# Another order of the routing's pieces in an attention step, in three iterations, with the experts' one-hot sums on Pool

## The chip, the cores and the metric

The kernel runs on one core of a Trainium2 chip. The metric is the device time of one execution in microseconds (us); the time given for a kernel is the median of several runs. A core has five engines that run their own instruction streams and meet at semaphores: TensorE (PE, matrix products and transposes), VectorE (DVE), ScalarE (ACT), GpSimd (POOL) and SyncE (SP, which here only issues DMAs).

## The reference, cut to what matters

One transformer layer: attention over 512 tokens and 64 context tokens in 8 batches, then a layer of 64 experts of which each token takes its 3 best, with room for 128 tokens an expert.

```
x = x + attention(layernorm(x), ctx)          # [8, 512, 256], 16 heads of 16; causal plus cross attention, y @ Wp + bp
xf = layernorm(x).reshape(4096, 256)
logits = xf @ gate_w + gate_b                 # [4096, 64]
top_l, top_i = jax.lax.top_k(logits, 3)
gates = jax.nn.softmax(top_l, axis=-1)
oh = jax.nn.one_hot(top_i.reshape(-1), 64)
pos = (jnp.cumsum(oh, axis=0) * oh).sum(-1) - 1     # place of a token in its expert's queue
buf = zeros(64, 128, 256).at[fe, pos].set(xf[tok], mode="drop")
h = gelu(einsum(buf, w1) + b1); y = einsum(h, w2) + b2
out = x + sum over a token's 3 experts of gate * y[expert, place]
```

## The kernel before

Three parts follow each other, with a barrier between: `project` (layer norm, queries, keys, values), `attend`, and `experts`. The change touches `attend` alone.

`attend` goes through 32 units (8 batches x 4 groups of 4 heads) and through 32 tiles of 128 tokens. Its loop is written out step by step (`unrolled`), and each engine has a function `step(a)` that is called for step 0, 1, 2 and so on; `a.back(k)` is the unit (or the tile) k steps earlier. In step s the engines work on several units at once. Unit s gets its scores by query in 13 pieces (`scores_by_query(a, k)` on PE), and DVE takes the largest of each (`maxima(a, k)`, M0 to M12 in the text). PE may be two pieces ahead: piece k waits until maximum k - 2 is done. Unit s - 1 (`m`) has its maxima split into three bf16 parts by Pool (`split_maxima`), transposed by PE (`maxima_to_rows`), copied by DVE (`copy_maxima`) and put by a DMA beside the queries. Unit s - 2 (`b`) gets its scores by key in 13 pieces (`scores_by_key`), ACT takes exponentials, Pool masks four blocks (`mask(b, 0)` to `mask(b, 3)`), and PE multiplies them with the values (`outputs(b, 0)`, `outputs(b, 1)`). Unit s - 3 (`o`) gets `outputs(o, 2)`, `outputs(o, 3)`, `cross_outputs`, is copied by ACT (`copy_outputs`), transposed by PE (`outputs_by_token`), divided by its denominators on DVE (`denominators`, `divide`) and added up by Pool (`add_outputs`). `outputs(b, 0)` writes the bank that the division of `o` reads, so it waits for that division.

The order of all this is written by hand: in each engine's `step` a loop over k from 0 to 12 does piece k and, at chosen k, the other work. An engine does its instructions in the order in which they stand; a wait holds all that stands behind it.

The routing of a tile of 128 tokens is spread over steps in the same way, from step LAG = 7 behind the tile's number on, in DEPTH = 6 steps before (`r[0]` to `r[5]`, tile s - 7 to tile s - 12). Its pieces in order: `y_by_channel` (PE), `copy_y` (ACT), `projection` (PE), `residual`, statistics and `variance` (DVE), `deviation` (Pool: one over the root, `r_rstd`), `shifted` (DVE), `normalise` (ACT), `normal_by_channel` (PE), `copy_normal` (ACT), `gate_logits` (PE), `largest`, `largest_index` and `compare` (DVE: which of 64 experts each of three choices is, `hot`), `choose` (the three one-hot rows added, `chosen`, and the counts so far, `sofar`), `negate` (Pool), `gates` (ACT), `places` (PE: a count over the tokens ahead), `pick` and `place_rows` (DVE), `scatter` (Pool: three DMAs into a table of slots). `projection`, `gate_logits` and `places` use one bank of PSUM by turns (R_BANK), the transposes another (T_BANK). After the 32 units come 12 steps before, in which the last units are finished and the last tiles are routed.

## Time and profile before

| | us |
|---|---|
| median of 3 runs | 1242.15 |
| lowest, highest of them | 1224.91, 1248.5 |
| the profiled execution's own time | 1224.93 |
| its span, first to last instruction | 1223.1 |

The page gives busy times over the whole span: PE 1061.4 us (87%), DVE 776.9 (64%), ACT 734.4 (60%), POOL 569.5 (47%). These are means over three parts with different limits. The rows below are of `attend`; L followed by a number is a line of the kernel, PEld is PE's loading of weights. A row of a timeline reads: start us, duration us, engine, line, operation, what is written <- what is read, shapes, how many were merged, and in brackets the engine's idle time ahead of it with what seems to have ended it.

### The profile page before, as it was taken

Reading aid. Unit: us, or ns where it says so; the run is one execution under the profiler, and the core shown is the slowest. Engines: PE = TensorE matmul, PEld = TensorE weight load, DVE = VectorE, ACT = ScalarE, POOL = GpSimd, SP = SyncE. Lnnn points to the kernel's source line nnn. Section 1 sums busy time; section 2 is a strip of 40 time slices with the busy share of each in tenths; the row PEclk is TensorE's granted clock in tenths of the full one; section 3 lists DMA queues with packets and bytes.
Section 4 is the critical chain, followed back from the end, with each engine's and each line's share of the span. In section 5 each row is a group of like instructions: output and inputs, shape, how many; then the busy total and the mean of one; then the engine's idle time right before and its main releaser. Section 6 shows DMA issues by size and latency. Waiting matters only on the chain. (4 is left out here: it accounts for less than half of the span.)

```text
span 1223.1 us, 25333 instructions
## 1 busy us (share of the span) xinstructions
PE 1061.4 (87%) x8340; PEld 782.9 (64%) x8340; DVE 776.9 (64%) x1796; ACT 734.4 (60%) x1500; POOL 569.5 (47%) x675
## 2 busy tenths in 40 slices
PE   4888698888888898888888654999999999999986
PEld 3676443444444444444443333999999999999985
DVE  4676486666777777777775552666666666666653
ACT  4666425555555555555555223777777777777763
POOL 2666512222444445554444563534555555554353
PEclk9999869999999999999998656999999999999998
DMA  5689947877687877777754511999999999999992
GB/s 169 186 264 253 290 62 97 109 100 115 102 110 115 110 114 107 116 104 108 114 108 142 176 36 36 305 328 344 335 332 335 334 329 340 334 330 336 329 308 31
DMA packets 212640, 241.31 MB, mean 197 GB/s; under 512 B 53006, under 2 KB 187613, under 8 KB 212547
## 3 DMA queue, kind: packets, MB, share of 16 engines
q1 hardware_dynamic: 195810, 222.05, 71.3%
q0 software_dynamic: 15552, 17.30, 7.4%
q8 instruction: 45, 0.74, 0.3%
q10 hardware_dynamic: 1188, 0.85, 0.3%
q14 instruction: 45, 0.37, 0.1%
HBM read 197.70 MB, written 41.68 MB: 196 GB/s over the span
## 5 line engine op out<-in xcount | busy, mean ns | idle before, releaser
L1031 ACT ACTIVATE pt<-ps 128x512 f32<-128x512 f32 (+1 forms) x352 | 193.4, 563 | 211.9 <-PE ps L894 210.9
L1307 POOL DMA_INDIRECT out_rows<-yg,tab x64 | 144.1, 2251 | 222.4 <-DMA out_rows<-yg,tab 192.2
L1341 PE MATMUL ps<-xgT,w_sb 128*128 128x128 f32 x2048 | 240.0, 276 | 0.0
L1341 PEld LDWEIGHTS ps<-xgT,w_sb 128*128 128x128 f32 x2048 | 234.5, 193 | 0.1
L1097 DVE CUSTOM_DVE_ANT_0 masked_scores<-ps,tri 128x384 bf16<-128x384 f32 (+1 forms) x256 | 154.8, 619 | 91.5 <-PE ps L849 90.7
L768 POOL TENSOR_SCALAR_AFFINE_SELECT pt<-pt 128x512 f32<-128x512 f32 x128 | 79.7, 634 | 238.7 <-ACT pt L1031 238.7
L1425 DVE TENSOR_TENSOR w_lo<-w_sb,w_hi 128x2048 fp32r<-128x2048 f32 x64 | 146.7, 2292 | 58.0 <-ACT w_hi L1390 58.0
L1390 ACT CAST w_hi<-w_sb 128x2048 fp32r<-128x2048 f32 x64 | 121.5, 1899 | 88.3 <-PE ps L1358 88.2
L849 PE MATMUL ps<-qk 96*128 96x384 bf16 (+3 forms) x512 | 144.8, 316 | 15.8 <-POOL before L827 9.8
L1395 ACT ACTIVATE hT<-ps,b1T 128x128 f32<-128x128 f32 x512 | 146.0, 368 | 14.1 <-PE ps L1341 8.9
L1356 PE MATMUL ps<-w_hi,h_hi 128*128 128x256 f32 x512 | 151.5, 296 | 0.0
L1357 PE MATMUL ps<-w_lo,h_hi 128*128 128x256 f32 x512 | 144.7, 283 | 0.0
L1358 PE MATMUL ps<-w_hi,h_lo 128*128 128x256 f32 x512 | 144.7, 283 | 0.0
L1110 DVE TENSOR_REDUCE negm<-ps 128x8 f32<-128x512 f32 (+2 forms) x160 | 107.6, 687 | 39.9 <-PE ps L852 33.2
L894 PE MATMUL ps<-qk 99*128 99x256 bf16 (+3 forms) x512 | 129.2, 304 | 1.0 <-ACT pt L1031 1.0
L906 PE MATMUL ps<-pt,vs 128*32 128x512 f32 (+3 forms) x1024 | 100.3, 464 | 34.1 <-POOL pt L768 34.1
L1429 DVE TENSOR_TENSOR h_lo<-hT,h_hi 128x512 fp32r<-128x512 f32 x128 | 88.3, 690 | 57.5 <-ACT h_hi L1400 57.4
L849 PEld LDWEIGHTS ps<-qk 96*128 96x128 bf16 x512 | 51.7, 102 | 112.3 <-DVE negm L1097 46.1
L795 POOL DMA_INDIRECT slot_table<-row,slot x96 | 96.4, 1004 | 36.2 <-issue 17.9
L1356 PEld LDWEIGHTS ps<-w_hi,h_hi 128*128 128x128 f32 x512 | 97.7, 191 | 7.7
L1357 PEld LDWEIGHTS ps<-w_lo,h_hi 128*128 128x128 f32 x512 | 98.0, 191 | 0.0
L1358 PEld LDWEIGHTS ps<-w_hi,h_lo 128*128 128x128 f32 x512 | 97.9, 191 | 0.0
(157 smaller groups left out, 1807.9 us busy)
## 6 DMA issues: line engine op xcount, KB each, us to landing
w_sb<-in_L_ffn_w SPq DMA_DIRECT2D x128, 1024.0 KB, 7.6
qk_parts<-parts SPq DMA_DIRECT2D x96, 192.0 KB, 4.4
qk<-qk_parts SPq DMA_DIRECT2D x32, 576.0 KB, 6.4
qk<-qk_parts SPq DMA_DIRECT2D x96, 128.0 KB, 7.2
qk<-qk_parts SPq DMA_DIRECT2D x96, 64.0 KB, 7.4
x_sb<-in_x SPq DMA_DIRECT2D x8, 512.0 KB, 5.2
v_rows<-va SPq DMA_DIRECT2D x8, 512.0 KB, 4.8
vs<-v_rows SPq DMA_DIRECT2D x32, 128.0 KB, 8.1
```

Source lines behind the costliest of these rows:

```text
L849: mm = pe.matmul(ps[:, bank, i * w:(i + 1) * w], qk[0:KQ, a.u, Q, h, t * P:(t + 1) * P], qk[0:KQ, a.u, K, h, 0:w], start=True, stop=(t > 1))
L894: mm = pe.matmul(ps[:, bank, i * WID[j]:(i + 1) * WID[j]], qk[0:KM, a.u, K, h, j * P:(j + 1) * P], qk[0:KM, a.u, Q, h, j * P:S], start=Tru ...
L1031: act.activation(dst, src, ACT.Exp).then_inc(b_exp, 1)
L1097: dve.tensor_tensor_reduce(out=masked_scores[:, k % 3, 0:w], in0=ps[:, bank, 0:w], in1=tri[:, S - w:S], scale=-1.0, scalar=-LOW, op0=ALU.a ...
L1307: pool.indirect_dma_start(out=out, out_offset=bass.IndirectOffsetOnAxis(ap=tab[:, a.s - 1, 0:1].bitcast(U32), axis=0), in_=yg[:, a.u], in_ ...
L1341: mm = pe.matmul(ps[:, 2 + 2 * (a.u % 2) + n // 4, (n % 4) * P:(n % 4 + 1) * P], w1_sb[:, a.u, c, n * P:(n + 1) * P], xgT[:, a.u % 2, c, : ...
L1356: pe.matmul(bank, h_hi[:, par, n, :], w2_hi[:, par, n, :], start=False, stop=False)
L1357: pe.matmul(bank, h_hi[:, par, n, :], w2_lo[:, par, n, :], start=False, stop=False)
L1358: mm = pe.matmul(bank, h_lo[:, par, n, :], w2_hi[:, par, n, :], start=False, stop=(n == FC - 1))
L1390: act.copy(w2_hi[:, a.u % 2], w2_sb[:, a.u]).then_inc(w2_hi_ready, 1)
L1395: act.activation(hT[:, a.u % 2, n, :], ps[:, 2 + 2 * (a.u % 2) + n // 4, (n % 4) * P:(n % 4 + 1) * P], ACT.Gelu, bias=b1T[:, bass.ds((a.b ...
L1425: dve.tensor_tensor(w2_lo[:, par], w2_sb[:, a.u], w2_hi[:, par].bitcast(F32), ALU.subtract).then_inc(w2_split, 1)
```

## The change

In `attend`: DEPTH goes from 6 to 3, so a tile's routing lies in three steps (`r[0]`, `r[1]`, `r[2]`: tile s - 7, s - 8, s - 9), and 9 steps follow the last unit in place of 12. `choose` moves from DVE, where it was one reduction and one addition, to Pool, as three additions of 64 columns with two drains between; a semaphore, `compared`, and a buffer, `pair`, are new. The pieces stand at other places in each engine's step, and the waits that keep the two banks in turn are adapted. The core of the diff:

```diff
-    LAG, DEPTH = 7, 6
+    LAG, DEPTH = 7, 3
@@ sync
-                if a.back(LAG).exists:
-                    load_x(a.back(LAG))
+                if a.back(LAG - 1).exists:
+                    load_x(a.back(LAG - 1))
@@ gpsimd
+            def choose(r):
+                pool.wait_ge(compared, r.s)
+                wait(pool, place_read, r.s - U + 1)
+                pool.tensor_tensor(pair[:], hot[:, r.u, 0], hot[:, r.u, 1], ALU.add)
+                pool.drain()
+                pool.tensor_tensor(chosen[:, r.u], pair[:], hot[:, r.u, 2], ALU.add)
+                pool.drain()
+                pool.tensor_tensor(sofar[:, (r.u + 1) % U], sofar[:, r.u], chosen[:, r.u], ALU.add).then_inc(hot_ready, 1)
...
+                r = [a.back(LAG + k) for k in range(DEPTH)]
+                if r[2].exists:
+                    choose(r[2])
+                    negate(r[2])
                 if m.exists:
                     split_maxima(m)
+                if r[1].exists:
+                    deviation(r[1])
                 if b.exists:
                     mask(b, 0)
+                if r[2].exists:
+                    scatter(r[2])
+                if b.exists:
                     mask(b, 1)
-                if a.back(LAG + 5).exists:
-                    scatter(a.back(LAG + 5))
                 if o.exists:
                     add_outputs(o)
                 if b.exists:
                     mask(b, 2)
                     mask(b, 3)
-                if a.back(LAG + 1).exists:
-                    deviation(a.back(LAG + 1))
-                if a.back(LAG + 3).exists:
-                    negate(a.back(LAG + 3))
@@ tensor, step
-                    if k == 1 and r[1].exists:
-                        projection(r[1])
+                    if k == 1 and r[0].exists:
+                        y_by_channel(r[0], m)
                     if k == 2 and o.exists:
                         cross_outputs(o)
+                    if k == 2 and r[2].exists:
+                        places(r[2])
                     if k == 3 and m.exists:
                         maxima_to_rows(m)
-                    if k == 5 and o.exists:
+                    if k == 5 and r[0].exists:
+                        projection(r[0])
+                    if k == 6 and o.exists:
                         outputs_by_token(o)
-                    if k == 5 and r[0].exists:
-                        y_by_channel(r[0], m)
-                    if k == 6 and r[3].exists:
-                        gate_logits(r[3])
-                    if k == 7 and r[2].exists:
-                        normal_by_channel(r[2])
-                    if k == 8 and b.exists:
+                    if k == 7 and r[1].exists:
+                        normal_by_channel(r[1], m)
+                    if k == 9 and r[1].exists:
+                        gate_logits(r[1])
+                    if k == 9 and b.exists:
                         outputs(b, 0)
                     if k == 11 and b.exists:
                         outputs(b, 1)
-                    if k == 11 and r[4].exists:
-                        places(r[4])
@@ scalar, step
+                    if k == 0 and r[2].exists:
+                        gates(r[2])
+                    if k == 2 and r[0].exists:
+                        copy_y(r[0])
+                    if k == 5 and r[1].exists:
+                        normalise(r[1])
+                    if k == 8 and r[1].exists:
+                        copy_normal(r[1])
@@ vector, step
+                    if k == 1 and r[1].exists:
+                        shifted(r[1])
+                    if k == 3 and r[2].exists:
+                        pick(r[2])
+                        dve.drain()
+                        place_rows(r[2])
+                    if k == 6 and r[0].exists:
+                        residual(r[0])
+                    if k == 9 and r[0].exists:
+                        between()
+                        dve.bn_stats(stats[:], x1[:, (r[0].s - 1) % 3])
+                    if k == 9 and r[1].exists:
+                        largest(r[1])
+                between()
+                if r[0].exists:
+                    dve.bn_aggr(mv[:, r[0].u % 2], stats[:])
+                if r[1].exists:
+                    largest_index(r[1])
+                if r[0].exists or r[1].exists:
+                    dve.drain()
+                if r[0].exists:
+                    variance(r[0])
+                if r[1].exists:
+                    compare(r[1])
```

What that does to the streams, at three places. First Pool, one full step from its head. Before it begins with the split of the maxima (`mparts`, `mrest`) and ends with `r_rstd` (`deviation`) and `neg_top` (`negate`); the DMAs are the scatter:

```order
L756 CAST mparts<-negm 128x32 [waits a_a_max,a_mT_psum]
L758 TENSOR_TENSOR mrest<-negm,mparts 128x32
L760 CAST mparts<-mrest 128x32
L762 TENSOR_TENSOR mparts<-mrest,mparts 128x32
L768 AFFINE_SELECT pt<-pt 128x4x128 [waits a_b_exp] x2
L795 DMA slot_table<-row,slot 8192x2 [waits a_row]
L795 DMA slot_table<-row,slot 8192x2 x2
L778 TENSOR_TENSOR y_all<-y 128x4x64 [waits a_oT_read]
L768 AFFINE_SELECT pt<-pt 128x4x128 [waits a_b_exp]
L768 AFFINE_SELECT pt<-pt 128x512 [waits a_b_exp]
L784 TENSOR_TENSOR r_rstd<-r_base,r_power 128x1 [waits a_xn,a_var]
L789 TENSOR_SCALAR neg_top<-top 128x1 [waits a_exp,a_top]
```

After, the same step's head, up to the scatter:

```order
L798 TENSOR_TENSOR pair<-hot 128x64 [waits a_compared]
L800 TENSOR_TENSOR chosen<-pair,hot 128x64
L802 TENSOR_TENSOR sofar<-sofar,chosen 128x64
L791 TENSOR_SCALAR neg_top<-top 128x1 [waits a_exp,a_top]
L758 CAST mparts<-negm 128x32 [waits a_a_max,a_mT_psum]
L760 TENSOR_TENSOR mrest<-negm,mparts 128x32
L762 CAST mparts<-mrest 128x32
L764 TENSOR_TENSOR mparts<-mrest,mparts 128x32
L786 TENSOR_TENSOR r_rstd<-r_base,r_power 128x1 [waits a_xn,a_var]
L770 AFFINE_SELECT pt<-pt 128x4x128 [waits a_b_exp]
L807 DMA slot_table<-row,slot 8192x2 [waits a_row]
L807 DMA slot_table<-row,slot 8192x2 x2
```

The three additions and `negate` now stand ahead of the split, `deviation` behind it (it came at the end of the step before), and the scatter ahead of the second mask.

Second DVE, from the last two maxima of a step (`negm` 128x2x4) to the first of the next. Before:

```order
L1110 TENSOR_REDUCE negm<-ps 128x2x4 [waits a_a_psum]
L1176 TENSOR_SCALAR r_base<-r_mv 128x1 [waits a_rstd]
L1110 TENSOR_REDUCE negm<-ps 128x2x4 [waits a_a_psum]
L1161 TENSOR_REDUCE chosen<-hot 128x64
L1163 TENSOR_TENSOR sofar<-sofar,chosen 128x64
L1168 TENSOR_TENSOR picked<-hot,ps 128x192 [waits a_place_psum]
L1171 RECIPROCAL einv<-esum 128x1 [waits a_exp]
L1187 TENSOR_REDUCE place<-picked 128x3 [waits a_table_out0]
L1188 TENSOR_SCALAR row<-eg,einv 128x3
L1190 SCALAR_TENSOR_TENSOR slot<-place,top_i 128x3
L1110 TENSOR_REDUCE negm<-ps 128x4 [waits a_m_split,a_a_psum]
L1110 TENSOR_REDUCE negm<-ps 128x2 [waits a_a_psum]
```

After:

```order
L1124 TENSOR_REDUCE negm<-ps 128x2x4 [waits a_a_psum] x2
L1232 BN_AGGR r_mv<-r_stats 128x2
L1163 MAX_INDEX top_i<-top,ps 128x8 [waits a_row]
L1182 TENSOR_SCALAR r_base<-r_mv 128x1 [waits a_rstd]
L1168 TENSOR_TENSOR hot<-expert,top_i 128x192 [waits a_place_read]
L1124 TENSOR_REDUCE negm<-ps 128x4 [waits a_m_split,a_a_psum]
L1124 TENSOR_REDUCE negm<-ps 128x2 [waits a_a_psum]
L1188 SCALAR_TENSOR_TENSOR shift<-r_mv,r_rstd 128x1 [waits a_xn,a_rstd]
L1124 TENSOR_REDUCE negm<-ps 128x2 [waits a_a_psum]
L1111 ISA masked_scores,negm<-ps,tri 128x384 [waits a_a_psum]
L1111 ISA negm 128x1
L1174 TENSOR_TENSOR picked<-hot,ps 128x192 [waits a_place_psum]
```

The sums (`chosen`, `sofar`) are gone, `hot` comes behind the last maximum, and `picked` with what follows it has moved behind the fourth maximum of the next step; `shift` stands where it stood, but what it waits for comes later on Pool.

Third PE, around the transposes of the outputs (`ps<-ident,o_sb`). Before, with the transposes of y, the gate's matmuls (`gb_sb`, `gw_sb`) behind them:

```order
L849 MATMUL ps<-qk 128x384 [waits a_a_max]
L894 MATMUL ps<-qk 128x384 [waits a_b_exp]
L924 MATMUL ps<-ident,o_sb 128x128 [waits a_o_copied]
L924 MATMUL ps<-ident,o_sb 128x128 x7
L934 MATMUL ps<-ident,y_all 128x128 [waits a_xnT_ready,a_mT_ready,a_y_ready]
L934 MATMUL ps<-ident,y_all 128x128
L849 MATMUL ps<-qk 128x384 [waits a_a_max]
L894 MATMUL ps<-qk 128x384 [waits a_b_exp]
L961 MATMUL ps<-gb_sb,one 128x64 [waits a_place_read,a_x1,a_xnT_ready]
L963 MATMUL ps<-gw_sb,xnT 128x64 x2
L849 MATMUL ps<-qk 128x512 [waits a_a_max]
L894 MATMUL ps<-qk 128x384 [waits a_b_exp]
```

After, from the scores by key of piece 4 on, with the projection (`bp_sb`, `wp_sb`) ahead of them:

```order
L909 MATMUL ps<-qk 128x384 [waits a_b_exp]
L864 MATMUL ps<-qk 128x384 [waits a_a_max]
L909 MATMUL ps<-qk 128x384 [waits a_b_exp]
L957 MATMUL ps<-bp_sb,one 128x256 [waits a_place_read,a_x1,a_yT_ready]
L959 MATMUL ps<-wp_sb,yT 128x256 x2
L864 MATMUL ps<-qk 128x384 [waits a_a_max]
L909 MATMUL ps<-qk 128x384 [waits a_b_exp]
L939 MATMUL ps<-ident,o_sb 128x128 [waits a_o_copied]
L939 MATMUL ps<-ident,o_sb 128x128 x7
L864 MATMUL ps<-qk 128x512 [waits a_a_max]
L909 MATMUL ps<-qk 128x384 [waits a_b_exp]
L969 MATMUL ps<-ident,xn 128x128 [waits a_yT_ready,a_xnT_ready,a_mT_ready,a_xn]
```

The transposes of the outputs moved behind piece 6, the projection came from piece 1 to a place ahead of them, and the gate went back to piece 9.

## Rows read from the trace of the kernel before

**Rows 1.** Table of stretches: from:to, us, engines' busy us (instructions), granted clock, DMA.
```profile
194.64:208.93 14.29, 12.28 (x112) 5.82 (x111) 9.08 (x25) 7.89 (x15) 4.13 (x9) 1.00 0.70 95
...
283.35:645.20 361.85, 319.80 (x2749) 168.21 (x2748) 269.05 (x869) 203.58 (x438) 168.26 (x299) 1.00 0.76 113
...
645.20:689.69 44.49, 33.59 (x219) 15.12 (x218) 20.66 (x61) 21.86 (x50) 21.18 (x34) 0.85 0.44 143
689.69:739.45 49.76, 26.43 (x96) 17.40 (x96) 25.43 (x111) 10.19 (x32) 31.38 (x39) 0.51 0.21 68
```
**Rows 2.** Timeline of PE in one full step.
```profile
504.85 1.09 PE L924 MATMUL ps<-ident,o_sb 128*128 128x128 f32 x8 [0.63 <-ACT o_sb L1038]
...
506.00 0.33 PE L849 MATMUL ps<-qk 96*128 96x384 bf16 x1
...
506.43 0.20 PE L961 MATMUL ps<-gb_sb,one 3*128 3x64 bf16 x1
...
507.05 0.38 PE L849 MATMUL ps<-qk 96*128 96x512 bf16 x1
...
509.30 1.10 PE L906 MATMUL ps<-pt,vs 128*32 128x512 f32 x8 [1.05 <-POOL pt L768]
510.33 0.39 PE L849 MATMUL ps<-qk 96*128 96x512 bf16 x1
...
510.78 0.38 PE L849 MATMUL ps<-qk 96*128 96x512 bf16 x1
...
513.07 0.40 PE L860 MATMUL ps<-cks,qk 96*128 96x64 bf16 x8
```
**Rows 3.** Timeline of DVE in the same step.
```profile
500.09 1.29 DVE L1110 TENSOR_REDUCE negm<-ps 128x4 f32<-128x512 f32 x2
...
503.50 0.55 DVE L1097 CUSTOM_DVE_ANT_0 masked_scores<-ps,tri 128x384 bf16<-128x384 f32 x1
...
508.08 0.35 DVE L1124 RECIPROCAL recip<-ps 128x32 f32<-128x32 f32 x1
508.51 0.69 DVE L1128 TENSOR_TENSOR y<-ps,recip 128x512 f32<-128x512 f32 x1
...
515.02 0.34 DVE L1168 TENSOR_TENSOR picked<-hot,ps 128x192 f32<-128x192 f32 x1
...
516.08 0.16 DVE L1190 SCALAR_TENSOR_TENSOR slot<-place,top_i 128x3 uint32<-128x3 f32 x1
```
**Rows 4.** Timeline of ACT in the same step.
```profile
508.29 0.60 ACT L1031 ACTIVATE pt<-ps 128x512 f32<-128x512 f32 x1 [0.17 <-PE ps L894]
508.78 0.37 ACT L1058 COPY xnT<-ps 128x256 f32<-128x256 f32 x1
```
**Rows 5.** Timeline of POOL at the end of that step and the next one's head.
```profile
514.80 0.57 POOL L784 TENSOR_TENSOR r_rstd<-r_base,r_power 128x1 f32<-128x1 f32 x1
...
516.17 0.25 POOL L758 TENSOR_TENSOR mrest<-negm,mparts 128x32 f32<-128x32 f32 x1 [0.41 <-issue]
516.55 0.21 POOL L760 CAST mparts<-mrest 128x32 bf16<-128x32 f32 x1
```
**Rows 6.** Two lines of POOL: durations ns min/median/max, first and last start us.
```profile
L758 POOL TENSOR_TENSOR mrest<-negm,mparts x32: 243/245/262, 160.3 to 647.7; 128x32 f32<-128x32 f32 x32
...
L323 POOL TENSOR_TENSOR parts<-rest,parts x50: 1149/1168/1185, 21.8 to 144.5; 128x512 bf16<-128x512 f32 x50
```
**Rows 7.** Timeline of all engines in the steps after the last scores.
```profile
676.74 1.77 DVE L1190 SCALAR_TENSOR_TENSOR slot<-place,top_i 128x3 uint32<-128x3 f32 x1
...
695.69 0.37 PE L942 MATMUL ps<-bp_sb,one 3*128 3x256 bf16 x1 [1.49 <-DVE picked L1168]
...
698.10 0.42 DVE L1139 TENSOR_TENSOR x<-ps,x_in_sb 128x256 f32<-128x256 f32 x1 [1.58 <-PE ps L944]
...
699.92 0.23 DVE L1145 MAX8 top<-ps 128x8 f32<-128x64 f32 x1 [0.62 <-PE ps L963]
...
700.62 0.36 DVE L1154 TENSOR_TENSOR hot<-expert,top_i 128x192 f32<-128x192 f32 x1
```

More of the change, by code:

```diff
@@ L657, in attend @@
         hot = sb("hot", [P, U, TOPK, E], F32)
+        pair = sb("pair", [P, E], F32)
         chosen = sb("chosen", [P, U, E], BF16)
@@ L967, in places @@
                 pe.wait_ge(hot_ready, r.s)
-                wait(pe, top_ready, min(r.s + 1, TOTAL))
                 wait(pe, place_read, r.s - 1)
@@ L1154, in compare @@
                 dve.tensor_tensor(hot[:, r.u], expert[:].rearrange("p (o e) -> p o e", o=1).to_broadcast([P, TOPK, E]),
-                                  top_i[:, r.u, 0:TOPK].rearrange("p (k o) -> p k o", o=1).to_broadcast([P, TOPK, E]), ALU.is_equal)
-            def choose(r):
-                dve.drain()
-                with nc.allow_low_precision(reason="sums of a one and zeros"):
-                    dve.tensor_reduce(chosen[:, r.u], hot[:, r.u].rearrange("p k e -> p e k"), AX.X, ALU.add)
-                dve.drain()
-                dve.tensor_tensor(sofar[:, (r.u + 1) % U], sofar[:, r.u], chosen[:, r.u], ALU.add).then_inc(hot_ready, 1)
+                                  top_i[:, r.u, 0:TOPK].rearrange("p (k o) -> p k o", o=1).to_broadcast([P, TOPK, E]), ALU.is_equal).then_inc(compared, 1)
             def pick(r):
@@ L1217, in step @@
                         divide(o)
-                    if k == 8 and r[1].exists:
+                    if k == 9 and r[0].exists:
                         between()
-                        dve.bn_aggr(mv[:, r[1].u % 2], stats[:])
-                    if k == 8 and r[3].exists:
-                        largest(r[3])
-                    if k == 9 and r[3].exists:
-                        dve.drain()
-                        largest_index(r[3])
-                    if k == 10 and r[3].exists:
-                        dve.drain()
-                        compare(r[3])
-                    if k == 11 and r[1].exists:
-                        between()
-                        variance(r[1])
-                    if k == 12 and r[3].exists:
-                        choose(r[3])
-                if r[4].exists:
-                    pick(r[4])
+                        dve.bn_stats(stats[:], x1[:, (r[0].s - 1) % 3])
[7 more added lines that the diff above has]
+                if r[0].exists or r[1].exists:
                     dve.drain()
-                    place_rows(r[4])
+                if r[0].exists:
+                    variance(r[0])
+                if r[1].exists:
+                    compare(r[1])
             dve.wait_ge(consts, 1)
```

43 lines of the change are left out of this document (15 added, 28 removed).

## The prediction

> **What bounds the kernel now.** I read the table of stretches first. From the first step with a whole routing to the last step with new scores, 283.35 to 645.20, lie 22 steps of 361.85 / 22 = 16.45 us; a step without routing took 14.29; the steps after the last scores took 44.49 and then 49.76 us, the latter at a granted clock of 0.51, TensorE's lower level [rows 1]. The experts' part behind them runs the same instructions before and after, so I look at these stretches alone. In a full step PE is busy 319.80 / 22 = 14.5 us, DVE 12.2, ACT 9.3, POOL 7.6 [rows 1]: PE is nearest to the bound and still loses 2 us a step.
>
> Next the timeline of PE in one step. Two waits stand out: 0.63 us before the transposes of the outputs (L924), ended by ACT's copy, and 1.05 us before `outputs(b, 0)` (L906) [rows 2]. The view names a POOL mask for the second, but the mask was done; the division on DVE ended at 508.51 + 0.69 = 509.20, and 0.10 later PE went on [rows 2, 3]. So the loop of a step before is: outputs, ACT's copy, eight transposes, maximum 6 and 7, reciprocal, division, outputs. Adding it up from starts gives 16.3 to 16.4, so the method misses about 0.1.
>
> **The two waits go.** The new order puts the projection and pieces 6 between the copy and the transposes, and pieces 9 and the gate's matmuls between the transposes and `outputs(b, 0)`. ACT's copy is then long done when PE comes to it, and the division too. What is late next is the head of the step. `compare` now ends DVE's step; Pool begins the next one with `choose`, `negate`, `split_maxima` and only then `deviation`; DVE stands at `shifted` behind maximum 1 until `deviation` is done. Behind `shifted` on DVE wait maximum 2 (for which PE's piece 4 waits), maximum 3, `pick`, `place_rows` and maximum 4 (for which PE's piece 6 waits). Before, `deviation` stood at the end of Pool's step and `shifted` found it done.
>
> **The new loop, from starts.** The names M2, M12 are the maxima.
> 1. `outputs(b, 0)` to piece 12: 513.07 - 509.30 = 3.77, less pieces 9, now ahead of it (510.78 - 510.33 = 0.45), less `places` and a short wait for M9, about 0.2: 3.1 [rows 2].
> 2. Piece 12's scores 0.40 + 0.05, then M12 0.60 (two reductions in 1.29, so 0.6 apart): 1.05 [rows 2, 3].
> 3. Largest index, drain, compare: from the end of MAX8 at 700.15 to the end of `hot` at 700.98 is 0.83; `bn_aggr` and `variance` are queued among them, about 0.1 together: 0.95 [rows 7].
> 4. `choose` on Pool is three sums of 64 columns with two drains, which no row shows. A sum of 32 columns takes 0.245, one of 512 takes 1.168 [rows 6]: 1.92 ns a column, so 0.31 each. A drain between two such costs 516.55 - 516.42 = 0.13, or 0.41 where the instruction ahead was queued [rows 5]. So 3 x 0.31 + 2 x 0.13 = 1.2, with 0.1 to wake Pool: 1.3. The bounds are 3 x 0.245 + 0.26 = 1.0 and 3 x 1.168 + 0.82 = 4.3; I take 1.2, since 64 columns are far nearer to 32, and since each sum starts on an idle engine.
> 5. `negate` and the first cast with the wait behind it: 516.17 - 515.37 = 0.80; the rest of the split 0.96 (0.38 from one start to the next, 0.21 + 0.13 + 0.24 by the same rows); `deviation` 0.57: 2.33 [rows 5].
> 6. `shifted` with wakes 0.2, M2 0.6, M3 0.48, `pick` with `place_rows` 515.02 to 516.19 = 1.17, M4 0.55: 3.0 [rows 3].
> 7. Pieces 6: 506.43 - 506.00 = 0.43; eight transposes of the ten in 504.85 to 506.00: 0.92. 1.35 [rows 2].
> 8. Piece 7 to piece 9, which waits for M7: 507.05 to 508.08 and 0.13: 1.16 [rows 2, 3].
> 9. Piece 9 to the gate, which waits for exponential 8 and the copy behind it: 508.29 to 508.78 + 0.37, with wakes: 1.0 [rows 4].
> 10. The gate's matmuls: 507.05 - 506.43 = 0.62 [rows 2].
>
> Sum 15.85, with the missing 0.1 about **15.9 against 16.45: 0.55 a step, 12 us in 22 steps**. PE's waits have moved, not gone: about 1.1 us before piece 4 and 0.5 before the gate take the place of 0.63 and 1.05.
>
> **The other parts.** Taking `choose` from DVE (0.8 us a step) gains nothing by itself: DVE idles at `shifted` longer than that. Pool's scatters move ahead of the mask of block 1; `outputs(b, 1)` needs that mask 6 us later, so they cost nothing in a full step. SP's loads of x and stores of rows stand one step nearer, and each finds its semaphore already raised; the maxima's rows (L709) leave 1.5 us later in the step, with 8 us until PE needs them. Steps without routing (four of 14.29, [rows 1]) gain about 0.6 each, since pieces 9 are taken out of the loop but piece 6 now waits for exponential 4; with the two steps where the routing starts: 3.5 us.
>
> **The end.** There are 9 steps behind the last scores instead of 12. In the first three (44.49 us before, [rows 1]) Pool's queue of sums, split, masks and scatters and PE's 10.6 us without scores by query give about 13, 12 and 10 us: 35.5. Then come four steps with all three tiles. Their chain at the lower clock: `choose` 1.2, `negate` and `deviation` 0.8, `shifted` and `pick` 0.6, projection 698.10 - 695.69 = 2.4, residual 0.42 and its wake, the gate 1.3, MAX8 to compare 1.25 [rows 7], wakes: 8.5. Two shorter steps are set by three scatters each, 7.9 and 7.4. 34 + 15.3 = 49.3 against 49.76: three steps fewer, each longer, and nothing won there. **9 us** in all.
>
> So 12 + 3.5 + 9 = 24.5 us, about 25. The profiled execution took 1224.9, so such a one would take **1200**. The median of the three runs is 17 above it, the mean of all four times 10; I put the new median 11 above the sum: **1211**.
>
> **A port.** The division of a slot, `slot`, takes 0.16 us in a full step and took 1.77 behind Pool's masks in the tail [rows 3, 7]. The Trainium skill, "SBUF — State Buffer", section "Who interferes with whom", says that a DVE instruction with two SBUF inputs contends with a GpSimd instruction that reads SBUF, and that the second fully blocks; that row agrees. By this rule `compare` (two SBUF inputs) would be held if Pool's last mask were still running, at most 0.6 us a step, so the step would be 16.5. By the timeline above the mask is done 1.5 us before `compare` starts, and the reductions that run beside `choose` read PSUM; the sum takes 0.
>
> **Rivals.**
> - *The head is longer.* If both drains in `choose` cost 0.41, or `compare` is held by a mask, 0.55 a step goes and only start and end are won: 12.5 us, 1223, within 2%. For it: the 0.41 occurs in every full step behind the first cast [rows 5]. Against: there the cast was queued behind two others. Chance 0.22.
> - *The head is hidden further.* If `choose` takes 1.0, the first cast's wait 0.13, and the gate's copy is ready in time, the step is 15.2: 22 x 1.25 + 12.5 = 40 us, 1196. Chance 0.15.
> - *Slower.* The sums on Pool take what the widest row says. At 4.3 us the step is 15.9 + 3.1 = 19.0, and 22 x 2.55 - 12.5 = 44 us are lost: 1280. It decides from `choose` = 3.4 us on, where the loss is 25 us. Against it: both rows of 32 and 512 columns lie on the line that gives 0.31. Chance 0.08, and with it goes any other wait in the head of that size.
> - *The forecast*, step 15.6 to 16.2, gains of 18 to 32 us: 0.55.
>
> A measurement of this kernel can tell about 2%, 25 us, from no change. The forecast lies on that border, so I give it half and half: faster 0.28 + 0.15, and a little more for the end, where a full clock would win some us: 0.47. Within 2%: 0.27 + 0.22, less that: 0.44. Slower 0.09. The range: 8 in 10 between a gain of 40 with a low run and a gain of 10 with a high one, 1188 to 1232; the forecast's own is 1199 to 1223.
>
> **What would show it.** Right: starts of piece 0 15.9 apart; the waits before the transposes and `outputs(b, 0)` gone; DVE idle 2 to 2.5 us before `shift` <- POOL `r_rstd`; a PE wait of about 1 us before a 128x384 piece, released by a DVE reduction; `pair` and `chosen` at 0.31. Wrong: sums on Pool of 0.5 or more; `hot` of more than 0.5; PE waiting for `place_psum`'s reader or for SP's row load; steps in the end of 10 us and more at the lower clock.

## The result, and the profile after

The median went from 1238.23 us (four runs, 1224.91 to 1248.5) to 1191.67 us (four runs, 1187.31 to 1195.97); the ratio of the means, without the 1248.5, is 0.966 with a 95% interval of 0.956 to 0.976. The forecast was 1211 with a range of 1188 to 1232: the time lies in that range, near its lower edge, and below the 1199 to 1223 that the prediction gave as the forecast's own. The profiled execution took 1189.27 us where 1200 was forecast for it; the sum of 24.5 us came out as 35.7. Now and then an execution of a kernel takes 20 to 150 us longer than its others; the comparisons leave such executions out, and where a profile below is of one (both experiments with late weights), only its attention part is read.

The stretches of the changed kernel that answer to [rows 1], as from:to, us, busy us of PE, PEld, DVE, ACT and POOL (instructions), granted clock, DMA share, GB/s:

```profile
181.23:280.61 99.38, 90.89 (x801) 45.03 (x802) 67.92 (x191) 58.46 (x114) 34.35 (x72) 1.00 0.79 106
194.86:208.49 13.63, 12.12 (x111) 5.73 (x111) 9.08 (x25) 8.03 (x15) 4.15 (x9) 1.00 0.71 100
280.61:622.84 342.23, 321.24 (x2753) 165.71 (x2751) 252.03 (x837) 201.84 (x440) 193.45 (x374) 1.00 0.78 117
622.84:667.00 44.16, 34.13 (x232) 18.11 (x231) 16.29 (x63) 22.23 (x53) 25.90 (x46) 0.89 0.60 199
667.00:712.07 45.07, 17.73 (x63) 11.52 (x62) 13.29 (x63) 6.61 (x21) 24.14 (x41) 0.50 0.11 36
712.07:713.99 1.92, 0.00 (x0) 0.00 (x0) 0.00 (x0) 0.00 (x0) 0.01 (x1) 0.50 0.01 0
713.99:1187.50 473.51, 455.18 (x3780) 438.87 (x3780) 283.14 (x320) 348.02 (x706) 229.70 (x129) 0.98 0.96 302
```

Three stretches of the kernel before that were not among its rows, for the same comparison:

```profile
180.36:283.35 102.99, 89.18 (x783) 43.22 (x783) 65.27 (x178) 56.68 (x110) 30.01 (x65) 1.00 0.75 101
739.45:744.08 4.63, 0.00 (x0) 0.00 (x0) 0.00 (x0) 0.00 (x0) 0.01 (x2) 0.50 0.01 0
744.08:1223.10 479.02, 455.97 (x3780) 438.87 (x3780) 283.79 (x320) 347.78 (x706) 227.53 (x129) 0.98 0.94 299
```

So the span's 35.6 us (1223.1 to 1187.5) come from here:

| stretch | before | after | gained | forecast |
|---|---|---|---|---|
| steps 3 to 9 (the routing's start) | 102.99 | 99.38 | 3.6 | 3.5 |
| 22 full steps | 361.85 | 342.23 | 19.6 | 12 |
| last scores to the end of the last scatter | 94.25 | 89.23 | 5.0 | 9 |
| last scatter to the experts' first instruction | 4.63 | 1.92 | 2.7 | 0 |
| experts | 479.02 | 473.51 | 5.5 | 0 |

(The steps ahead of step 3 took 0.9 longer.) The experts' instructions are the same in both; their time is looked at again below.

One full step of the changed kernel. First PE; a row reads as in [rows 2]:

```profile
488.82 0.34 PE L864 MATMUL ps<-qk 96*128 96x384 bf16 x1 [0.55 <-DVE negm L1124]
...
491.26 1.04 PE L939 MATMUL ps<-ident,o_sb 128*128 128x128 f32 x8
...
494.29 0.20 PE L977 MATMUL ps<-gb_sb,one 3*128 3x64 bf16 x1 [0.37 <-ACT xnT L1072]
...
495.01 1.09 PE L921 MATMUL ps<-pt,vs 128*32 128x512 f32 x8
```

The waits of 0.63 before the transposes (now L939) and of 1.05 before `outputs(b, 0)` (now L921) [rows 2] are gone, and two smaller ones have come: 0.55 before piece 4 and 0.37 before the gate. DVE and POOL at the step's head:

```profile
484.02 0.35 DVE L1168 TENSOR_TENSOR hot<-expert,top_i 128x192 f32<-128x192 f32 x1
...
488.00 0.16 DVE L1188 SCALAR_TENSOR_TENSOR shift<-r_mv,r_rstd 128x1 f32<-128x1 f32 x1 [2.25 <-POOL r_rstd L786]
```
```profile
484.45 0.32 POOL L798 TENSOR_TENSOR pair<-hot 128x64 f32<-128x64 f32 x1 [1.89 <-DVE hot L1168]
485.18 0.32 POOL L800 TENSOR_TENSOR chosen<-pair,hot 128x64 bf16<-128x64 f32 x1 [0.40 <-issue]
485.64 0.31 POOL L802 TENSOR_TENSOR sofar<-sofar,chosen 128x64 bf16<-128x64 bf16 x1
...
486.46 0.25 POOL L760 TENSOR_TENSOR mrest<-negm,mparts 128x32 f32<-128x32 f32 x1
...
487.40 0.57 POOL L786 TENSOR_TENSOR r_rstd<-r_base,r_power 128x1 f32<-128x1 f32 x1
```

The reader sees the new loop in them: `hot` ends, Pool sums, negates, splits and makes `r_rstd`, and DVE stands 2.25 us at `shift` for that; everything behind `shift` on DVE, and PE's piece 4 with it, follows.

### The profile page after: what moved, and what is told of

The parts are those of the page before. It is cut to its first block and busy times, and to the rows that moved or that the text cites. A ratio compares the mean times of both kernels' runs of the same rounds, so it can differ in the third digit from the quotient of the medians.

```text
span 1187.5 us, 25418 instructions
## 1 busy us (share of the span) xinstructions
PE 1055.9 (89%) x8340; PEld 779.2 (66%) x8340; DVE 745.0 (63%) x1732; ACT 731.6 (62%) x1500; POOL 598.8 (50%) x771
## 3 DMA queue, kind: packets, MB, share of 16 engines
q10 hardware_dynamic: 1188, 0.85, 0.2%
## 5 line engine op out<-in xcount | busy, mean ns | idle before, releaser
L1310 POOL DMA_INDIRECT out_rows<-yg,tab x64 | 150.3, 2349 | 214.7 <-DMA out_rows<-yg,tab 189.6
L1393 ACT CAST w_hi<-w_sb 128x2048 fp32r<-128x2048 f32 x64 | 121.5, 1898 | 88.1 <-PE ps L1361 87.9
L864 PE MATMUL ps<-qk 96*128 96x384 bf16 (+3 forms) x512 | 145.4, 317 | 26.7 <-DVE negm L1124 14.5
L1124 DVE TENSOR_REDUCE negm<-ps 128x8 f32<-128x512 f32 (+2 forms) x160 | 110.1, 690 | 40.8 <-PE ps L875 19.4
L770 POOL TENSOR_SCALAR_AFFINE_SELECT pt<-pt 128x512 f32<-128x512 f32 x128 | 82.4, 644 | 91.5 <-ACT pt L1045 91.3
L921 PE MATMUL ps<-pt,vs 128*32 128x512 f32 (+3 forms) x1024 | 99.0, 459 | 2.3 <-POOL pt L770 2.3
```

The source lines that it names most:

```text
L864: mm = pe.matmul(ps[:, bank, i * w:(i + 1) * w], qk[0:KQ, a.u, Q, h, t * P:(t + 1) * P], qk[0:KQ, a.u, K, h, 0:w], start=True, stop=(t > 1))
L1310: pool.indirect_dma_start(out=out, out_offset=bass.IndirectOffsetOnAxis(ap=tab[:, a.s - 1, 0:1].bitcast(U32), axis=0), in_=yg[:, a.u], in_ ...
L1393: act.copy(w2_hi[:, a.u % 2], w2_sb[:, a.u]).then_inc(w2_hi_ready, 1)
```

## The experiments

The first asks which link the new loop hangs on. In all kernels below, the time of a full step is the distance from one start of piece 0 to the next that most of the 22 steps have, and "the end" is the stretch from the last scores to the last scatter.

### The sums back on DVE

```diff
 # gpsimd, head of the step
-                    choose(r[2])
                     negate(r[2])
 # vector, end of the step
                     compare(r[1])
+                    choose(r[1])       # one reduction, one addition, as before
```

> The changed kernel with one part undone: the one-hot sum and the count are back on DVE (one reduction, one addition), at the end of DVE's step behind the compare; the order of all else stays as changed. Theory A, the loop of a step runs through Pool's head: in the changed kernel shift on DVE stood 2.25 us for r_rstd, the last link of a head of which 1.5 us are the three sums. Without them r_rstd is about 1.5 us earlier, the wait of shift falls to 1.0 or less, the 0.55 before piece 4 goes, and a full step is 14.7 to 15.0 us in place of 15.52: 12 to 18 us less over the 22. Theory B, the gain came from taking the sums off DVE (0.8 us a step there): a full step is 16.3, 17 us more over the 22. Both theories: the steps after the last scores change by 0.7 us each or less.

The profiled execution took 1165.45 us. Its 22 full steps, its end, and what its page of waits says of `shift` (us in total, times, longest us):

```profile
281.38:610.87 329.49, 319.64 (x2753) 167.86 (x2751) 268.83 (x881) 202.27 (x440) 175.24 (x308) 1.00 0.80 121
610.87:686.36 75.49, 49.15 (x293) 28.11 (x292) 36.34 (x144) 29.02 (x74) 42.36 (x59) 0.72 0.42 138
```
```profile
DVE shift L1185 <- POOL r_rstd L786: 5.2, 6, 1.9
```

A step takes 14.94 us: theory A. `shift` had waited 78.2 us in 31 steps in the changed kernel. PE is now busy 319.64 of 329.49 us, 97%, so the step has come near PE's own bound; what PE still waits for is the gate, 0.37 us in nearly every full step, behind ACT's copy (us in total, times, longest us, in the stretch from 300 to 600 us):

```profile
PE ps L966 <- ACT xnT L1061: 7.5, 20, 0.4
```

What neither theory had is the end: 75.5 in place of 89.2, 1.5 us in each of nine steps on the mean. The three sums take 1.50 us on Pool, so there they seem to stand on the chain at full length. The move of the sums thus works against the rest of the change.

### Deviation first on Pool

```diff
+                if r[1].exists:
+                    deviation(r[1])
                 if r[2].exists:
                     choose(r[2])
                     negate(r[2])
                 if m.exists:
                     split_maxima(m)
-                if r[1].exists:
-                    deviation(r[1])
```

> The changed kernel with one thing moved: on Pool deviation (r_rstd) stands first in the step, ahead of the three sums, negate and the split of the maxima; the instructions are the same. Theory A, the wait of shift for r_rstd is what the step's loop runs through: r_rstd comes about 2.4 us earlier, the wait of 2.25 us at shift and the 0.55 before piece 4 go, and a full step is 14.7 to 15.0 us in place of 15.52, 12 to 18 us less over the 22; the sums and the split come 0.6 later and hold nobody. Theory B, the head is not on the loop and the wait at shift is slack: the step stays at 15.5 and shift merely waits less.

1175.51 us. The full steps, and the wait of `shift`:

```profile
283.15:612.33 329.18, 314.80 (x2751) 167.01 (x2751) 258.32 (x837) 200.18 (x440) 194.39 (x374) 1.00 0.80 121
```
```profile
DVE shift L1188 <- POOL r_rstd L786: 7.3, 7, 2.1
```

14.96 us a step with the same instructions on the same engines is theory A again, and it shows that it is the place of `r_rstd` behind the sums, not the sums' work as such, that costs 0.56 us a full step. The end is 86.5 us: there the sums are on the chain wherever `deviation` stands.

### Two moves alone

```diff
 # the kernel before, tensor
-                    if k == 5 and o.exists:
+                    if k == 6 and o.exists:
                         outputs_by_token(o)
-                    if k == 8 and b.exists:
+                    if k == 9 and b.exists:
                         outputs(b, 0)
```

> The kernel before with two moves alone on PE: the transposes of the outputs (outputs_by_token) from ahead of piece 6's own place at k = 5 to k = 6, and outputs(b, 0) from k = 8 to k = 9. The routing keeps its six steps, its pieces and its places, and the sums stay on DVE. Theory A, the gain of a full step comes from the two waits of PE that these moves cover (0.63 and 1.05 us before): the step without routing is 13.6 as in the changed kernel (14.29 before), and a full step 15.5 to 15.8 us in place of 16.45, 14 to 20 us less over the 22. Theory B, the order of the routing's own pieces made the gain: a full step stays within 0.2 of 16.45 though the step without routing falls.

1204.64 us; the step without routing took 13.63. All full steps, then one ahead of the first scatter and a later one, and the one new wait of PE in the later step:

```profile
278.82:631.70 352.88, 322.73 (x2750) 167.17 (x2749) 273.36 (x869) 201.00 (x438) 167.28 (x298) 1.00 0.76 115
294.73:310.31 15.58, 14.61 (x126) 7.61 (x127) 11.15 (x36) 8.81 (x20) 5.31 (x12) 1.00 0.74 113
342.03:358.13 16.10, 14.68 (x127) 7.61 (x128) 12.74 (x41) 9.15 (x20) 7.98 (x15) 1.00 0.88 125
```
```profile
488.12 0.67 PE L906 MATMUL ps<-pt,vs 128*32 128x256 f32 x8 [0.44 <-POOL pt L768]
```

Neither theory, quite. The two moves give 0.66 us where there is no routing and 0.9 in step 11, which has routing but no scatter (15.58 against 16.52), as A has it; once the scatters run, the step is 16.10 and only 0.35 of it is left. In those steps two things are new: PE waits 0.44 for mask 2 or 3 of `outputs(b, 2)`, behind the scatters on Pool; and DVE's addition of the counts takes 0.55 instead of 0.19 us while Pool masks.

### Two moves, and the sums on Pool behind mask 3

This was to tell those two apart: with the sums off DVE, the second cannot be the cause.

```diff
 # the kernel above, gpsimd
                     mask(b, 3)
+                if a.back(LAG + 3).exists:
+                    choose(a.back(LAG + 3))
 # vector
-                    if k == 12 and r[3].exists:
-                        choose(r[3])
```

> The kernel before with the two moves on PE (outputs_by_token to k = 6, outputs(b, 0) to k = 9) and the sums on Pool behind mask 3 besides. With the two moves alone the first full steps took 15.58 us and the later ones 16.10; in the later ones the addition of the counts on DVE stood 0.43 and took 0.55 us in place of 0.19 while Pool masked. Theory A, that addition is what the moved step runs into: without it on DVE all full steps take 15.5 to 15.7. Theory B, the step of 16.1 is set by Pool's mask that comes late for outputs(b, 2) (0.44 us a step): 16.1 or more, since the sums stand on Pool ahead of nothing that the masks wait for but make Pool's step longer.

1209.64 us. Steps 11 and 12 took 15.58 us, those from 13 on 16.09, and PE waits the same 0.44 us for Pool's mask ahead of `outputs(b, 2)`. Theory B. What holds the moved step is Pool's queue: three scatters and the addition of y between mask 1 and mask 2. The changed kernel puts the scatters ahead of mask 1, and that wait does not occur in it. That this move is worth the 0.5 us follows from the steps with and without scatters; it was not run by itself.

### The sums on Pool alone

```diff
 # the kernel before, gpsimd
                     mask(b, 3)
+                if a.back(LAG + 3).exists:
+                    choose(a.back(LAG + 3))
 # vector
-                    if k == 12 and r[3].exists:
-                        choose(r[3])
```

> The kernel before with one part alone: the sums leave DVE and stand on Pool as three additions behind mask 3; the routing keeps its six steps and the order of all else. Theory A, the move of the sums gains nothing by itself since DVE is not on the loop of a step before (the loop is outputs, copy, transposes, division): a full step stays at 16.3 to 16.55 us. Theory B, DVE was near the bound and 0.8 us a step less on it shows: 15.9 or less, 11 us or more over the 22.

1234.09 us, beside 1215.4 to 1224.3 for the kernel before on that chip. Pool behind mask 3:

```profile
501.18 0.32 POOL L800 TENSOR_TENSOR chosen<-pair,hot 128x64 bf16<-128x64 f32 x1 [0.40 <-issue]
...
503.01 0.25 POOL L760 TENSOR_TENSOR mrest<-negm,mparts 128x32 f32<-128x32 f32 x1
```

Theory A: 16.44 us in most full steps. The move of the sums gains nothing by itself, and it makes the end longer, from 94.25 to 102.8. The rows show something else: the gap of 0.41 that stood behind the first cast [rows 5] stands behind `pair` now, and the one behind the cast has shrunk to 0.15. It belongs to the first drain on Pool behind the scatters, not to the cast: in the kernel before, which issues its first scatter at 328.2 us, the gap behind the cast is 0.15 in every step up to 317.6 us and 0.41 or more in every step from 335.4 on.

### A longer head

```diff
                 pool.tensor_tensor(sofar[...], sofar[...], chosen[...], ALU.add).then_inc(hot_ready, 1)
+                for i in range(3):
+                    pool.drain()
+                    pool.tensor_tensor(pad[:, i], hot[:, r.u, 0], hot[:, r.u, 1], ALU.add)
```

> The changed kernel with three more additions of 64 columns on Pool, each behind a drain, between the counts and negate in the head of the step; nobody reads what they write. They put about 1.4 us more into the head (three times 0.31 and three gaps of 0.15). Theory A, Pool's head lies on the loop of the step at full length: a full step is 16.7 to 17.0 us in place of 15.52, and the step without routing stays at 13.63. Theory B, the head has slack: less than 0.5 us of it shows. In the steps after the last scores both expect 0.7 to 1.4 us more each.

1256.24 us. The additions, then a step at full clock, a later one, and all full steps:

```profile
316.08 1.24 POOL L806 TENSOR_TENSOR pad<-hot 128x64 f32<-128x64 f32 x3 [0.16 <-issue]
```
```profile
313.18:330.09 16.91, 14.81 (x126) 7.60 (x127) 11.45 (x39) 9.24 (x20) 9.72 (x20) 1.00 0.66 104
364.06:383.85 19.79, 17.69 (x128) 9.43 (x127) 11.55 (x39) 9.26 (x20) 9.76 (x20) 0.83 0.62 89
...
279.25:678.00 398.75, 351.36 (x2751) 183.93 (x2751) 252.88 (x837) 203.38 (x440) 214.57 (x440) 0.93 0.64 100
```

Theory A to the tenth: 1.24 + 0.16 = 1.40 us of Pool, 16.91 - 15.52 = 1.39 us of step. The end grew by 12.3 us, 1.4 a step, as both theories allowed. But 22 x 1.39 = 31 us are not the 56.5 that the stretch grew by (398.75 - 342.23). In three groups of three or four steps the granted clock falls, to 0.83 in the one shown, some of their time at TensorE's lower level, and a step takes 18.5 to 20.3 us. Ahead of the first group PE had idled 2.1 of each 16.91 us; in the kernel before, at 1.9 of 16.45 [rows 1], the clock stayed at 1.00. Neither theory had that.

### The experts' weights three steps later

```diff
-                if 0 <= a.s - TOTAL < U:
-                    load_expert(..., a.s - TOTAL, a.s - TOTAL)
+                if 3 <= a.s - TOTAL < U + 3:
+                    load_expert(..., a.s - TOTAL - 3, a.s - TOTAL - 3)
```

> The changed kernel with one thing moved: SP issues the loads of the first experts' weights three steps later. In the changed kernel the second step behind the last scores took 15.5 us where 12 were summed, at a DMA share of 1.03, and Pool stood 2.2 us between two of its sums in it. Theory A, the weights' transfers in that step held Pool (and what is issued behind it): that step is 12 to 13.5 us, the gap goes, and the whole end from the last scores to the last scatter is 2 to 4 us shorter than 89.2, if the later transfers, now in steps that issue little else, do not hold those. Theory B, the gap has to do with the clock or with Pool itself: the step stays at 15 to 16.

1250.27 us, of which only the end is read. First Pool in the end of the changed kernel, then the same place three steps later here:

```profile
636.32 0.31 POOL L798 TENSOR_TENSOR pair<-hot 128x64 f32<-128x64 f32 x1
638.86 0.32 POOL L800 TENSOR_TENSOR chosen<-pair,hot 128x64 bf16<-128x64 f32 x1 [2.23 <-issue]
...
705.22 0.32 POOL L800 TENSOR_TENSOR chosen<-pair,hot 128x64 bf16<-128x64 f32 x1 [1.04 <-issue]
```
```profile
653.52 0.32 POOL L800 TENSOR_TENSOR chosen<-pair,hot 128x64 bf16<-128x64 f32 x1 [2.31 <-issue]
...
665.96 0.32 POOL L800 TENSOR_TENSOR chosen<-pair,hot 128x64 bf16<-128x64 f32 x1 [3.92 <-issue]
...
687.96 0.32 POOL L800 TENSOR_TENSOR chosen<-pair,hot 128x64 bf16<-128x64 f32 x1 [4.17 <-issue]
```

The cause of theory A is right and its gain wrong. The second step of the end takes 12.3 us and has its gap back at 0.40, but the gap went where the loads went, and there it occurs three times, at 2.3, 3.9 and 4.2 us; the end is 97.2 us, 8 longer. What Pool waits for in that gap is between `pair` and `chosen`, where a drain stands, and it is long where scatters were issued shortly before and large transfers run.

### The scatters last

```diff
-                if r[2].exists:
-                    scatter(r[2])          # between mask 0 and mask 1
...
                     mask(b, 3)
+                if r[2].exists:
+                    scatter(r[2])
```

> The changed kernel with the three scatters of a step moved on Pool behind mask 3, so that the sums of the next step stand right behind them. It is a measurement of the gap between pair and chosen, not meant to be faster: the scatters now stand in the head's way, 1.7 us a step. Theory A, the drain between pair and chosen waits until the scatters ahead of it on Pool have landed (2.2 us from a scatter's start to its landing where the transfers are few, 5.9 where the weights' loads run, by the trace of before): the gap is 0.9 to 1.1 us in every full step in place of 0.40, the other drain's stays at 0.15, and a full step is 17.4 to 18 us. Theory B, the gap of 2.23 us in the end had to do with something else: it stays at 0.40 in the full steps.

1458.95 us. Pool around the end of one step, the DMA issues in the 1 us around the last scatter's (count, median us from issue to landing), and that step as a stretch:

```profile
339.52 0.97 POOL L807 DMA_INDIRECT slot_table<-row,slot  x1 [0.30 <-issue]
340.50 0.35 POOL L798 TENSOR_TENSOR pair<-hot 128x64 f32<-128x64 f32 x1
348.79 0.32 POOL L800 TENSOR_TENSOR chosen<-pair,hot 128x64 bf16<-128x64 f32 x1 [7.95 <-issue]
...
350.07 0.24 POOL L760 TENSOR_TENSOR mrest<-negm,mparts 128x32 f32<-128x32 f32 x1 [0.15 <-issue]
```
```profile
qk<-qk_parts SPq DMA_DIRECT2D x1, 128.0 KB, 8.1
...
slot_table<-row,slot POOLq DMA_INDIRECT x1, 9.0
```
```profile
309.58:337.17 27.59, 17.52 (x126) 8.96 (x127) 11.54 (x39) 9.31 (x20) 8.91 (x18) 0.75 0.43 64
```

The mechanism of theory A, at eight times its size; the step is 27.3 us on the mean and not 17.4 to 18. The last scatter was issued at 339.52 and took 9.0 us, so it landed at 348.5; `chosen` starts at 348.79. The pattern holds through this run: in 30 of 31 steps `chosen` starts 0.26 us after the last scatter has landed (0.57 in the other). Here the scatters fall together with SP's loads of the next unit's queries and values, which take 8 us themselves, hence 9.0 and not 2.2; in the steps of the end, where those loads are over, most of the scatters take 2.1 again. The second drain stays at 0.15, and 0.15 + 0.26 is also the 0.40 of an ordinary step, where the scatters have long been done. In the changed kernel the same 0.26 us gives its last step's gap: scatter at 702.86, about 2.1 us to landing by the trace of before, `chosen` at 705.22.

### The two together, the weights once more, and both kernels timed

With the sums on DVE and `deviation` first:

> The changed kernel with the sums back on DVE behind the compare, and deviation first on Pool, both together. Theory A, each alone took the loop through Pool's head away and left PE as the bound (14.94 and 14.96 us a step, 14.3 to 14.5 of them busy): together a full step is 14.9 to 15.0, no more gained; the end behind the last scores is 74 to 77 us as with the sums on DVE alone, and the time 1162 to 1170. Theory B, the two gains add: 14.4 a step.

The ratio to the kernel before is 0.956 (0.951 to 0.961), the runs 1165.0 to 1171.6 us; a step takes 14.95 us, the end 76.0. Theory A in the numbers: the gains do not add. Both cures take away the same wait of `shift`, so the second finds little left of it; what remains of the step is PE's 14.5 us of work and the 0.37 before the gate, which neither cure touches. That PE's work alone is the bound, as theory A has it, is not shown.

With the sums on DVE and the weights three steps later:

> The changed kernel with the sums back on DVE behind the compare, and the first experts' weights loaded three steps later. Theory A, if the weights' transfers hold the second step behind the last scores here too: the end is 72 to 75 us in place of 75.5 with the sums on DVE alone, and the time 1160 to 1168, unless the experts' part then waits for its weights. Theory B, that step is held by nothing of the kind: 75 to 76 us, and the experts start no earlier.

The end is 75.5 us as without the delay: theory B, as it should be where no drain stands behind the scatters of these steps. The ratio is 0.959 (0.954 to 0.964).

The changed kernel again, and the sums on DVE (the first experiment) timed beside it:

> The changed kernel once more, beside the next one on the same chip. All theories: 1187 to 1196 us, the steps and the end as in its first profile; the experts' part, from PE's first product on, 465 to 474 us as in the other runs, since nothing in it differs.

> The changed kernel with the sums back on DVE behind the compare, timed beside the changed kernel itself. Theory A, the sums on Pool cost 0.57 us in each of 22 full steps and 1.4 us in each of the 9 steps behind the last scores, as the first profiles had it: 24 to 27 us less than the changed kernel, 1163 to 1171. Theory B, much of the difference of the two first executions was run to run: 10 us or less.

The changed kernel gave 1187.7 and 1190.6 us, where the kernel before gave 1220.0 to 1230.4 on the same chip; with the sums on DVE four runs gave 1166.3 to 1174.2, a ratio to the kernel before of 0.957 (0.952 to 0.963). The profiled pair is 24.3 us apart (1190.6 and 1166.3), the means 18.4. So the version with the sums on DVE is faster than both kernels, by some 20 us than the changed one: somewhat less than theory A's 24 to 27, clearly more than B's.

The second profile of the changed kernel has the same full steps, but not the same end. Its first two steps there, by the starts of `pair`, and the gap in the second:

```profile
626.24:640.93 14.69, 12.98 (x87) 6.57 (x85) 5.32 (x23) 8.81 (x20) 8.79 (x17) 0.88 0.59 189
640.93:653.45 12.52, 11.38 (x86) 5.38 (x84) 4.16 (x16) 8.70 (x20) 8.10 (x14) 1.00 0.98 323
```
```profile
642.52 0.32 POOL L800 TENSOR_TENSOR chosen<-pair,hot 128x64 bf16<-128x64 f32 x1 [1.27 <-issue]
```

In the first profile the two took 13.5 us at a granted clock of 1.00 and 15.1 at 0.89, with a gap of 2.23 us in the second. So the fall of the clock comes now in one step and now in the other, the gap is 1.27 or 2.23 us, and the whole end is 87.9 us here and 89.2 there.

## Why the prediction was right, and where it was off

**The two waits.** Right: both are gone, and a step without routing fell from 14.29 to 13.63 as summed.

**The median.** It was put 11 us above what was forecast for the profiled execution, by the spread of the kernel before; the four runs lie within 8.7 us, and their median is 2.4 above the profiled one. Of the 19 us by which the time is below 1211, this makes 8.6. The other 10.7 are the profiled execution's, about: 7.6 won beyond the forecast in the full steps, 5.5 in the experts' part and 2.7 ahead of it, neither of which had a term, less 4 at the end and 0.9 ahead of step 3. "Faster" had been given 0.47, so that it is faster was not called in advance.

**The full step.** Right in mechanism, a third of a us too long: 342.23 / 22 = 15.56 on the mean, 15.52 in most steps, against 15.9, and just below the 15.6 to 16.2 that the forecast gave itself. What is late next is Pool's head, as forecast; the padded head proves it with 1.39 us of step for 1.40 us on Pool, and either way of shortening it frees the step. Within the head two wrong terms cancelled, and that is luck: `choose` took 1.50 us and not 1.2, since its first drain took 0.40 and not 0.13, and the gap behind the first cast fell from 0.41 to 0.15. The prediction had put that 0.41 down to a queued cast; it belongs to the first drain behind the scatters, and this drain now stands in `choose`. So from the end of `hot` to the end of `r_rstd` the head is 3.6 us, as summed. The rest are tenths: `outputs(b, 0)` to piece 12 took 2.96 us and not 3.1, index to compare 0.85 and not 0.95, `shift` to M4 2.9 and not 3.0, piece 6 with the transposes 1.2 and not 1.35, against which the gate's matmuls took 0.72 and not 0.62. And 0.1 had been added because the method had missed it in the loop before; here the plain sum of 15.85 was already too much. A few tenths in as many terms, times 22, are the 7.6 us that were won beyond the forecast.

**PE's new waits** were forecast as 1.1 before piece 4 and 0.5 before the gate; they are in these places, behind these releasers, and 0.55 and 0.37, since the loop around them is shorter than summed.

**"Taking `choose` from DVE gains nothing by itself"** was right (16.44 us a step with that move alone), but the prediction stopped there. At the head of Pool's step the sums stand on the loop, and there they cost 0.57 us in each full step and 1.5 in each step of the end. The sum of the change as a whole was made; that one part of it worked against the rest was not said.

**"Pool's scatters ... cost nothing in a full step"** missed what their new place is worth: with the two moves on PE alone they hold masks 2 and 3, and the step is 16.1.

**The end.** Forecast 9, measured 5. The terms (13, 12, 10, four of 8.5, 7.9 and 7.4) add up to 84.3, half a us less than the prediction made of them, since 13, 12 and 10 are 35.0 and not 35.5; the nine steps took 4.9 us more. By the starts of `pair` the first took 13.5 us (622.84 to 636.32), the second 15.1 (to 651.40), the third 9.1, the next four 35.3 together, the last two 8.1 and 8.2. The term that failed is the first drain in `choose`, taken as 0.13 us. In the four steps it took 0.40 to 0.51, and this is the 0.3 us by which each of them was too long. In the last step, right behind the scatters, it took 1.04. In the second it took 2.23, for the scatters whose landing the experts' weights delayed. How much of the second step's 3.1 us is the drain's stays open: the granted clock was 0.89 in it, and in the second profile, at 1.00 and with a gap of 1.27, it took 12.5 us. The prediction had taken a drain as 0.13 or 0.41 and had no row where one stands behind scatters under load.

**The start** was right in the first profile, 3.6 against 3.5. In the second one of its steps took 17.1 us in place of 14.8, and 1.4 were won.

**Not forecast.** From the last scatter's end to the experts' first instruction 2.7 us went, from 4.63 to 1.92. This too is a drain. The barrier ahead of the experts has one on Pool (L623), which starts only when semaphores have told that every scatter has landed: at 740.84 us in the kernel before, whose last scatter landed at 740.56. Its duration (ns) in the kernel before, with the sums on DVE, with the sums on Pool alone, and in the changed kernel:

```profile
L623 POOLq DRAIN  x1: 2989/2989/2989, 740.8 to 740.8; - x1
L623 POOLq DRAIN  x1: 2254/2254/2254, 687.7 to 687.7; - x1
L623 POOLq DRAIN  x1: 539/539/539, 752.0 to 752.0; - x1
L623 POOLq DRAIN  x1: 294/294/294, 713.5 to 713.5; - x1
```

Since the last drain ahead of it Pool has issued 36, 27, 6 and 3 scatters. So it takes 0.082 us more for each ((2.99 - 0.29) / 33, and the other two lie on that line), although all have landed; every other kernel here has one of these four counts and the time that goes with it. Three scatters are 0.25 us, the difference between the gaps of 0.40 and 0.15 in an ordinary step. The experts' 5.5 us are not the change's: from PE's first product on they took 471.6 us in the profile before, 466.2 after, and 465.2 to 473.9 in the profiles of the other kernels that are read whole, changed or not.

**The rivals.** "Hidden further" (step 15.2, 1196 us) came nearer to the time than the forecast's 1211, and the step lies between the two. Of its conditions a `choose` of 1.0 did not hold (1.50), a wait of 0.13 behind the first cast nearly did (0.15), and the gate's copy was late by 0.37; that its time came so near is luck. "The head is longer" fell: of the drains in `choose` only the first took 0.40. Its second cause, `compare` held by a mask, did not occur in full steps, where `hot` took 0.35 us. In the first step of the end `hot` began beside one of Pool's masks, ended 0.25 us behind it and took 0.59:

```profile
633.65 0.67 POOL L770 TENSOR_SCALAR_AFFINE_SELECT pt<-pt 128x512 f32<-128x512 f32 x1
```
```profile
633.98 0.59 DVE L1168 TENSOR_TENSOR hot<-expert,top_i 128x192 f32<-128x192 f32 x1
```

The Trainium skill's rule ("SBUF — State Buffer", section "Who interferes with whom"), by which a DVE instruction with two SBUF inputs contends with a GpSimd instruction that reads SBUF, agrees with these two rows. Another `hot`, at 659.00 us, took 0.93; it began beside a scatter's issue and would at 0.35 us have ended 0.27 before Pool's next addition started, so its first part stays unexplained.

"Slower" had its turning point at a `choose` of 3.4 us. That was too far out: the padded head, 1.50 + 1.40 = 2.9 us, gave 1256.24 us beside 1221.16 for the kernel before. The price per step was right, but the rival left out that the clock falls in some of the longer steps (56.5 - 30.6 = 26 us) and that the end's nine steps each pay as well (12.3 us).

## What to carry to other kernels

When work is moved to an idle engine, look at which instruction of that engine the loop will wait for next, and put that one first: here the same instructions in another order on Pool, or the sums left where they were, were worth 0.57 us a step.
